# Scanning all tokens tile by tile, with each tile's experts beside the next tiles' scans

**Trace summary.** One profiled execution on the slowest core, in us unless ns is written; L12 is line 12 of the kernel. 1 busy time (PEld: TensorE's weight loads), 2 busy tenths in 40 slices (PEclk: granted clock), 3 DMA queues, 4 the chain that ended last, 5 costly groups with the idle time before them and its releaser, 6 DMA issues.

```text
span 207.7 us, 3238 instructions; the slowest of 8 cores (203.9 to 207.7 us)
## 1 busy us (share of the span) xinstructions
PE 179.6 (86%) x1023; PEld 123.7 (60%) x1023; DVE 167.2 (80%) x321; ACT 102.2 (49%) x263; POOL 100.1 (48%) x94
## 2 busy tenths in 40 slices
PE   4895598858979999966989989996999699999990
PEld 1453343313354543643658867775887599999990
DVE  5469899999999899669799999999979965352323
ACT  2179596699429975404222233332213256666660
POOL 7308405867747577431545746792554563031001
PEclk9999955555555555585599999999599879999998
DMA  5002039120000068000000000000000000000000
GB/s 85 24 19 27 14 55 319 54 24 0 0 0 11 17 168 231 21 12 0 3 0 0 0 0 3 2 2 3 13 2 0 3 0 0 17 2 0 16 0 13
DMA packets 9465, 6.02 MB, mean 29 GB/s; under 512 B 2264, under 2 KB 8424, under 8 KB 9448
## 3 DMA queue, kind: packets, MB, share of 16 engines
q1 hardware_dynamic: 9448, 5.82, 11.4%
HBM read 4.96 MB, written 0.46 MB: 26 GB/s over the span
## 4 chain that ended last, share of the span: by engine, by line
PE 34%; DVE 21%; issue 12%; ACT 4%; DVEq 0%; POOLq 0%; POOL 0%; ACTq 0%
DVE state L1056 9%; PE h_bank L858 7%; PE drive L778 6%; PE y_bank L871 6%; DVE term L1072 5%; PE misc L820 5%; PE c_rows L797 3%; ACT decay L615 3%; PE drive L871 2%; PE drive L858 1%; DVE attn_shift L1094 1%; PE c_rows L858 1%; DVE ffn_acc L1143 1%; DVE gate_p L1116 1%; PE misc L838 1%
## 5 line engine op out<-in xcount | busy, mean ns | idle before, releaser
L528 POOL TENSOR_TENSOR y_acc<-y_acc,term 128x512 f32<-128x512 f32 x56 | 71.1, 1272 | 37.8 <-DVE term L1072 37.4
L1056 DVE TENSOR_TENSOR_SCAN state<-decay,drive 128x512 f32<-128x512 f32 x64 | 77.6, 1213 | 4.2 <-PE drive L778 3.4
L778 PE MATMUL drive<-b_spread,u_rows 128*128 128x128 bf16 x256 | 55.1, 406 | 9.6 <-DVE state L1056 5.9
L649 ACT ACTIVATE hidden<-h_bank,late 128x128 f32<-128x128 f32 x96 | 30.7, 364 | 50.4 <-PE h_bank L858 50.1
L615 ACT ACTIVATE decay<-delta,a_neg 128x252 f32<-128x252 f32 (+1 forms) x88 | 45.4, 591 | 9.1 <-DVE state L1056 7.4
L778 PEld LDWEIGHTS drive<-b_spread,u_rows 128*128 128x128 bf16 x256 | 33.8, 154 | 23.6 <-DVE state L1056 15.2
L1072 DVE TENSOR_TENSOR term<-state,c_rows 128x512 f32<-128x512 f32 x56 | 37.2, 664 | 0.0
L858 PE MATMUL h_bank<-z2T,w_up 128*128 128x128 f32 x192 | 34.8, 308 | 0.0
L797 PE MATMUL c_rows<-c_sb,chunk_rows 12*128 12x512 bf16 (+1 forms) x64 | 32.5, 507 | 1.2 <-DVE term L1072 1.2
L858 PEld LDWEIGHTS h_bank<-z2T,w_up 128*128 128x128 f32 x192 | 27.8, 208 | 5.5 <-issue 3.1
L871 PE MATMUL y_bank<-w_down,hidden 128*128 128x128 f32 x192 | 27.1, 287 | 1.2 <-DVE ffn_acc L1143 0.8
(11 more groups left out here) (153 smaller groups left out, 173.3 us busy)
## 6 DMA issues: line engine op xcount, KB each, us to landing
w_up<-in_W SPq DMA_DIRECT2D x1, 2048.0 KB
w_down<-in_W SPq DMA_DIRECT2D x8, 256.0 KB
b_spread<-b_rep SPq DMA_DIRECT2D x48, 8.0 KB
x_in<-in_x SPq DMA_DIRECT2D x2, 128.0 KB, 3.2
out<-z_tok SPq DMA_DIRECT2D x4, 64.0 KB, 1.6
c_parts_dram<-cb_part SPq DMA_DIRECT2D x2, 96.0 KB, 2.4
c_sb<-c_parts_dram SPq DMA_DIRECT2D x6, 32.0 KB
late<-in_late SPq DMA_DIRECT2D x1, 160.5 KB, 3.7
```

The costliest lines, as they stand in the source:

```text
L528: nc.gpsimd.tensor_tensor(sums, sums, term[:, a % TERM_RING, :, :], ALU.add).then_inc(term_added, 1)
L649: nc.scalar.activation(hidden[:, unit % HIDDEN_RING, :], up_bank(unit)[:, 0:P], ACT.Gelu, bias=b_up[:, e, k:k + 1]).then_inc(hidden_ready, 1)
L778: last = nc.tensor.matmul(to[:, n, :, :], u_rows[:, h * HBLOCKS + q, :], b_spread[k][:, :, q, first:first + GROUP], start=True, stop=True)
L1056: nc.vector.tensor_tensor_scan(state[:, i % STATE_RING, :], decay[:, decay_slot(h, g), w, :, :].rearrange("p n t -> p (n t)"), drive[i % 2 ...
```

**Old kernel.**

| | us |
|---|---|
| time, median of 3 | 209.53 (209.21 to 210.54) |
| profiled execution, its time | 209.48 |
| its span (slowest core, 3) | 207.7 |
| TensorE matmul busy | 179.6 |
| VectorE busy | 167.2 |
| ScalarE busy | 102.2 |
| GpSimd busy | 100.1 |

**Computes.**

```python
x = x + _layernorm(attn(_layernorm(x)))        # x: (8, 512, 128)
x = x + _layernorm(ffn(_layernorm(x)))

# attn: a state-space scan that starts anew in each chunk of 64 tokens; 128 channels d, 64 states n
xn = _rmsnorm(x, norm_w)
delta_lo, Bs, Cs = split(xn @ x_proj_w.T, [8, 8 + 64])
delta = softplus(delta_lo @ dt_proj_w.T + dt_proj_b)
def step(h, inp):
    dt, bt, ct, xt = inp
    h = exp(dt[..., None] * A) * h + dt[..., None] * bt[:, None, :] * xt[..., None]
    return (h, einsum('mdn,mn->md', h, ct))
out = (y + xn * D) @ out_proj_w.T

# ffn: all 8 experts are computed for each token, the two with the highest gate are summed
gate = softmax(flat_x @ w_gate.T)
cw = (one_hot(topk_idx, 8) * topk_scores[..., None]).sum(axis=1)
h = gelu(einsum('td,edh->teh', flat_x, W1) + b1, approximate=False)     # 8 x 128 x 512
y = einsum('teh,ehd->ted', h, W2) + b2
out = einsum('ted,te->td', y, cw)
```

**Change tried.** All steps go tile by tile: all eight groups of a tile's two chunks, then the next tile. Tiles are complete after steps 15, 31, 47 and 63. The decays of tile 0's groups 0 to 3 and of tile 1's are instructions of 126 columns, those of groups 4 to 7 are made for tiles 0 and 1 together (252 columns), and those of tiles 2 and 3 together (252). Each tile's experts have a start of their own, steps 23, 48, 60 and 78, with three units a step while scans run and two after. ScalarE makes the decays of tiles 2 and 3 in two parts: two groups before tile 0's gelus, six after them from step 34, with a table load on each side. The buffers that lay in the experts' down weights move, and those weights are loaded earlier. The skip product becomes one instruction. An expert's sum is added one step after it is started instead of two, and ahead of the step's product.

```diff
-TOGETHER = (7, 4)
+TOGETHER = (0, 0)
...
+def decay_runs():
+    half = GROUPS // 2
+    runs = [(0, 1, g) for g in range(half)]
+    runs += [(0, 2, g) for g in range(half, GROUPS)]
+    runs += [(1, 1, g) for g in range(half)]
+    return runs + [(2, 2, g) for g in range(GROUPS)]
+RUNS_FIRST = len(RUNS) - GROUPS + 2
...
+FREE_TILE = TILES - 1
+LATE_UNITS = FREE_TILE * UNITS
...
+            for e in range(EXPERTS):
+                sp.dma_start(w_down[:, e, :, :], W2[e].rearrange("(k p) d -> p k d", p=P)).then_inc(ffn_loaded, 16)
             sp.wait_ge(b_rep_ready, 4)
             sp.wait_ge(drive_shown, last_use(0, 0) + 1)
             spread(1, 0)
-            sp.wait_ge(u_turned, CHUNKS)
-            for e in range(EXPERTS):
-                sp.dma_start(w_down[:, e, :, :], W2[e].rearrange("(k p) d -> p k d", p=P)).then_inc(ffn_loaded, 16)
...
+            def decays(r, n):
+                j, many, g = RUNS[r]
+                chunk = j % HTILES * TCHUNKS
+                if n == 0 and j >= HTILES:
+                    act.wait_ge(scanned, STEP_OF[0, g, HCHUNKS - 1] + 1)
+                nc.scalar.activation(decay[:, g, chunk:chunk + many * TCHUNKS, n, 1:CHUNK],
+                                     delta[:, j * P:(j + many) * P].rearrange("p (w t) -> p w t", t=CHUNK)[:, :, 1:CHUNK],
+                                     ACT.Exp, scale=a_neg[:, g * GROUP + n:g * GROUP + n + 1]).then_inc(decay_ready, 1)
...
             for i in range(LAST):
...
+                for j, s in slots_at(i):
+                    if s < UNITS:
+                        gelu(j * UNITS + s)
+                if i == DECAYS_AT:
+                    nc.scalar.preload_act_table_set("natural_log_exp_and_others")
+                if DECAYS_AT <= i < DECAYS_AT + len(RUNS) - RUNS_FIRST:
+                    for n in range(GROUP):
+                        decays(RUNS_FIRST + i - DECAYS_AT, n)
+                if i == DECAYS_AT + len(RUNS) - RUNS_FIRST:
+                    nc.scalar.preload_act_table_set("gelu_and_others")
...
+                if i <= STEPS:
+                    product(i - 1)
                 for j in range(TILES):
                     for e in range(EXPERTS):
                         if i == add_at(j, e):
                             add_expert(j, e)
-                if i <= STEPS:
-                    product(i - 1)
...
-ATTEND_AT = (31, 41, 57, 67)
+ATTEND_AT = (17, 33, 49, 67)
...
-Z2_AT = (34, 46, 64, 77)
+Z2_AT = (21, 37, 53, 77)
...
-WEIGHTS_AT = (39, 55, 67, 81)
+WEIGHTS_AT = (25, 41, 57, 81)
...
-SLOTS_FROM = 36
-SLOTS_BESIDE, SLOTS_ALONE = 8, 2
-ADD_LAG = 2
-def first_slot(i):
-    beside = (min(i, STEPS) - SLOTS_FROM) * SLOTS_BESIDE // 4
-    return min(max(beside + max(i - STEPS, 0) * SLOTS_ALONE, 0), SLOTS_ALL)
+DECAYS_AT = 34
+SLOTS_FROM = (23, 48, 60, 78)
+SLOTS_BESIDE, SLOTS_ALONE = 3, 2
+def first_slot(j, i):
+    since = SLOTS_FROM[j]
+    beside = max(min(i, STEPS) - since, 0) * SLOTS_BESIDE
+    alone = max(i - max(since, STEPS), 0) * SLOTS_ALONE
+    return min(beside + alone, UNITS + DOWN_LAG)
+ADD_LAG = 1
```

More of the change, by code:

```diff
@@ L67 @@
 ADDS_BEFORE = [sum(g > 0 for _, g, _ in ORDER[:i]) for i in range(STEPS)]
[L70 to L82, removed]
+def decay_runs():
[4 more added lines that the diff above has]
+    return runs + [(2, 2, g) for g in range(GROUPS)]
+RUNS = decay_runs()
+RUN_OF = {(j + n, g): r for r, (j, many, g) in enumerate(RUNS) for n in range(many)}
+RUNS_FIRST = len(RUNS) - GROUPS + 2
 STATE_RING = 3
@@ L113 @@
 DOWN_LAG = 3
-SLOTS_ALL = TILES * UNITS + DOWN_LAG
-LATE_UNITS = HTILES * UNITS
-LAST_SLOTS = [(q + 1) * KT - 1 + DOWN_LAG for q in range(TILES * EXPERTS)]
+FREE_TILE = TILES - 1
+LATE_UNITS = FREE_TILE * UNITS
+LAST_SLOTS = [(e + 1) * KT - 1 + DOWN_LAG for e in range(EXPERTS)]
 WARM = (5, 5, 5, 8, 4)
@@ L176, in sandwich_kernel @@
         w_down = sb("w_down", [P, EXPERTS, KT, DIM])
-        scratch = w_down[:, :, :, :].rearrange("p e k d -> p (e k d)")
         b_down = sb("b_down", [EXPERTS, DIM])
@@ L203, in sandwich_kernel @@
         skipT = xnT
[L204 to L208, removed]
+        soft_pos = x_mid[:, :, :].rearrange("p j d -> p (j d)")
+        soft_abs = zn_tok[:, :, :].rearrange("p j d -> p (j d)")
         delta = sb("delta", [P, TOK])
@@ L222, in sandwich_kernel @@
         c_sb = sb("c_sb", [HALVES * C_ROWS, STATE, CHUNK], BF16)
-        decay = sb("decay", [P, DECAY_SLOTS, HCHUNKS, GROUP, CHUNK])
+        decay = sb("decay", [P, GROUPS, HCHUNKS, GROUP, CHUNK])
         state = sb("state", [P, STATE_RING, GROUP * CHUNK])
@@ L226, in sandwich_kernel @@
         y_acc = [sb(f"y_acc{h}", [P, GROUP, HTOK]) for h in range(HALVES)]
+        late_sums = y_acc[1][:, :, :].rearrange("p n t -> p (n t)")
+        u_slots = late_sums[:, 0:2 * TOK].bitcast(BF16).rearrange("p (q s t) -> p q s t", s=SLOTS, t=BLOCK)
+        b_slots = late_sums[:, 2 * TOK:4 * TOK].bitcast(BF16).rearrange("p (q s t) -> p q s t", s=SLOTS, t=BLOCK)
         warm = state[:, 0, :].bitcast(BF16)[:, 0:GROUP * CHUNK]
@@ L255, in experts_bank @@
         def experts_bank(j, e):
-            return drive[0] if j >= HTILES and e % 2 else y_bank
+            return drive[0] if j >= FREE_TILE and e % 2 else y_bank
         def up_bank(unit):
@@ L599, in u_rows_of, with skip @@
                                h_bank[w % 2][:, :]).then_inc(u_rows_ready, 1)
[L601 to L617, removed]
+            def skip():
+                act.wait_ge(z_turned, 1)
+                act.wait_ge(u_ready, 2)
+                nc.scalar.activation(skipT[:, :], y_bank[:, :], ACT.Copy, scale=const["d_skip"]).then_inc(skip_ready, 1)
+            def decays(r, n):
[6 more added lines that the diff above has]
+                                     ACT.Exp, scale=a_neg[:, g * GROUP + n:g * GROUP + n + 1]).then_inc(decay_ready, 1)
             act.wait_ge(w_dt_shown, 1)
@@ L660, in start_acc @@
                 nc.scalar.copy(ffn_acc[:, j % ACC_RING, :], close_bank(j)[:, 0:DIM]).then_inc(acc_started, 1)
-            for d in range((GROUPS + TWICE) * GROUP + 1):
+            for d in range(RUNS_FIRST * GROUP + 1):
                 for w in range(HCHUNKS):
@@ L684, in _ @@
                 if d == SKIP_AFTER:
[L686 to L689, removed]
+                    skip()
+                if d == (len(RUNS) - GROUPS) * GROUP:
                     act.wait_ge(delta_ready, 2)
[L692 to L696, removed]
+                if d < RUNS_FIRST * GROUP:
+                    decays(*divmod(d, GROUP))
             nc.scalar.preload_act_table_set("gelu_and_others")
@@ L700, in _ @@
                 for j in range(TILES):
-                    if i == Z2_AT[j] and j > 0:
+                    if i == Z2_AT[j]:
                         turn_z2(j)
@@ L706, in _ @@
                         start_acc(j)
-                for s in slots_at(i):
-                    if s < TILES * UNITS:
-                        gelu(s)
+                for j, s in slots_at(i):
[8 more added lines that the diff above has]
+                    nc.scalar.preload_act_table_set("gelu_and_others")
         @block.tensor
@@ L751, in turn_u, with turn_z @@
                 last.then_inc(u_turned, 1)
-            def turn_z(h):
-                pe.wait_ge(z_ready, h + 1)
+            def turn_z():
+                pe.wait_ge(z_ready, HALVES)
                 pe.wait_ge(b_rep_ready, 2 * HALVES)
-                for n, j in enumerate(tiles(h)):
-                    last = nc.tensor.transpose((y_bank, misc)[h][:, n * P:(n + 1) * P], z_tok[:, j, :], ident)
+                for j in range(TILES):
+                    last = nc.tensor.transpose(y_bank[:, j * P:(j + 1) * P], z_tok[:, j, :], ident)
                 last.then_inc(z_turned, 1)
@@ L804, in attend @@
                     if n == 0:
-                        pe.wait_ge(skip_ready, HALVES)
+                        pe.wait_ge(skip_ready, 1)
                         if j == TILES - 1:
@@ L865, in down @@
                 if k == 0:
-                    wait_for(pe, expert_added, j * EXPERTS + e - (1 if j > HTILES or j == HTILES and e > 0 else 0))
-                    if j == HTILES and e == 1:
+                    wait_for(pe, expert_added, j * EXPERTS + e - (1 if j == FREE_TILE and e > 0 else 0))
+                    if j == FREE_TILE and e == 1:
                         pe.wait_ge(scanned, STEPS)
@@ L913, in _ @@
                         turn_u(1, w)
-                for h in range(HALVES):
-                    if i == TURN_Z_AT[h]:
-                        turn_z(h)
+                if i == TURN_Z_AT:
+                    turn_z()
                 for j in range(TILES):
@@ L929, in _ @@
                         show_bias(j)
[L931 to L934, removed]
+                for j, s in slots_at(i):
+                    if s < UNITS:
+                        up(j * UNITS + s)
+                for j, s in slots_at(i):
                     if s in LAST_SLOTS:
                         for k in range(KT):
```

(50 more changed lines are left out.)

**After the run.** Run time went up by 14.3%.

The changed kernel takes 240.19 us (238.52 to 247.93, 4 runs) against 209.75 us (209.21 to 210.54, 4 runs) of the kernel before beside it: a ratio of 1.1425, 95% interval 1.1327 to 1.1522. The run of 247.93 us, in which most cores were granted less clock than in the others, is not in the ratio. The loss of 30 us lies wholly in the scans, and the experts left behind them did not get shorter.

The account below looks back on a forecast made before the run. Scans paced by VectorE, then the remaining experts paced by TensorE, were taken to set the end: 209.5 - 8 + 5 + 3 - 3 + 1 = 207.5, leaned to 206.5 us, range 200 to 214.

Parts of the forecast that it names:

- Three units are near TensorE's limit: In scan steps with experts, three units instead of two put 1.35 us beside drive and row broadcast; 3 us charged, clock included.
- a shorter stretch of low clock: On TensorE, the shorter stretch at the lower clock level gives back 3 us against the 3 us charged.
- units moved out of the tail: Tail after the last scan: 76 of 128 units issued by then instead of 56; twenty fewer are worth 9 us.
- 8 us expected: Tail: gain counted for twenty fewer units, the last tile's chain just covered by tile 2's 20 remaining units.
- The price of a unit: Expert matmuls in the tail at full clock: 1.79 us per expert of one tile (four units), so 0.45 us a unit.
- the stall: ScalarE, six decay groups held back until step 34 with a 1.3 us table load: one stall of about 1 us.
- the 59 forecast: ScalarE's decays in all: 160 calls make 59 us where 88 made 45; most of it hides.
- VectorE's extra work: VectorE before the last scan: five more expert additions, one more tile to finish, one more gate; 5 us.
- The way to the other side: Scans: three units at lower clock delay drives, scans end 15 us later, 215 us; slower by over 1% had 0.26.

**Why the prediction was wrong.**

**Main cause.** The experts were packed into spans with three units to a scan step, and TensorE cannot do three beside a step in the time VectorE needs for it; the lower clock, which lasted longer with three, about doubled the cost. With two units a step takes 1.95 us at full clock (2.4 GHz), which is what VectorE needs for its scan, product and share of additions; with three, a step that ends an expert takes 3.01 us at full clock, 2.8 us in the mean of four steps, and 5 us at half (1.2 GHz). Giving the kernel before three units a step instead of two, with the same 56 units issued by the last scan and the same tail, took it from 210.35 to 224.81 us. Giving the changed kernel two instead of three, with 62 units instead of 76 before the last scan, took it from 240.19 to 221.49 us.

How much is rate and how much is clock shows in the two stretches that carry the changed kernel's experts, scans 23 to 35 and 48 to 63. Together they take 63.6 us in the kernel before and 66.9 us in the changed kernel with two units a step. With three they take 75.9 us in a run with idle matmuls added, on a core whose clock was at 0.97 and 0.96 there, and 88.2 us on the slowest core of the changed kernel, where the clock was at 0.50 from 73 to 99 us and at 0.53 from 148 to 161. So of the 25 us that they grew, about 12 are there at nearly full clock, 3 of them with two units a step as well, and about 12 come with the lower clock.

**"Three units are near TensorE's limit": the step that failed.** The prediction added 1.35 us of expert work to the drive and the row of C, called the sum near the limit, and charged 3 us in all for it and the clock, less 3 us for a shorter stretch of low clock. So this term stood at nothing where 25 us were measured. The prediction never made the sum for one step: from one start to the next, 0.64 us for the drives, 0.31 for the row, 0.95 for two ups and the wait for a bank, and 1.11 for the third up and the downs come to the 3.01 that the trace shows. The wait is one that a price per unit cannot show: the third up product needs an up bank back from ScalarE, and with two banks TensorE's weight loads stand still for 0.43 us each time, its matmuls for 0.24. Scans 23 to 35 took 41.1 us instead of 26.8, and scans 48 to 63 took 47.1 instead of 36.8.

**Where the hidden capacity went.** The gain was booked as units moved out of the tail. In the kernel before, the steps from 36 on carried their two units almost for nothing. In the changed kernel the steps 35 to 47 carry none, as tile 1's have to wait for their span, and TensorE is busy 23 of 33 us there. So 24 units were taken out of free places and set into dear ones. An estimate from these rows, all at full clock: 12 units in six steps of 1.95 us take 11.7 us; in four steps of 2.8 us and two empty ones of 1.7 us they take 14.6. Twenty units fewer in the tail at 0.45 us each could not pay for that.

**The clock.** The prediction saw that experts would begin at the lower clock and set the cost off against a shorter stretch of low clock later. Instead it stayed low for most of the first span and the start of the second, where the kernel before had it up after about 5 us of experts. Its size is shown by the run with two idle matmuls added to most of steps 8 to 22 and to steps 36 to 47: there a core granted 0.912 on average had a span of 220.8 us and one granted 0.853 had 232.8; the slowest core of the changed kernel, granted 0.771, had 238.6. At full clock the steps still took 3 us, and the span of 220.8 us was 13 us above the 207.7 of the kernel before, but only 2.3 above the 218.5 of the changed kernel with two units a step, whose tail is longer. So the excess over two units a step is for the most part paid through the lower clock. Why the clock rose later with three units a step (about 15 us behind the first unit instead of 5 in the kernel before) stays open. The Trainium skill says of this clock (TensorE: Matmul & The Clock Gate, "Part 1: The HAM clock gate") that it follows how busy the engine has recently been. The page's two levels, 1.2 and 2.4 GHz, agree with this trace. The busy time of the profile's records does not tell them apart here: the records fill 25.49 of the 26.00 us at 0.50, and 13.82 of the 15.00 us behind them at 1.00.

**The tail: 8 us expected, none measured.** It went from 42.0 to 41.2 us although it holds 52 units instead of 72. The price of a unit was read from rows of units that write to four banks in turn; the change lets tile 2's last 20 use only two, and an expert then takes 2.32 us, not 1.79. The last tile's gate product stands in TensorE's order where its input isn't there, 3.01 us of idle time, and a stretch at lower clock follows it. With four banks for those units and the gate product two steps later, the kernel took 234.29 us and the tail 36.0: most of the expected gain exists and had been turned into new waits.

**ScalarE: the stall was small, as forecast.** 160 decays took 58.6 us in all instead of 45.4, within half a microsecond of the 59 forecast, and their price per length held. The forecast was one stall of 1 us from the six groups held back: cutting them to one column per chunk shortened scans 35 to 48 by 0.5 us, from 33.1 to 32.6, and the time by 2.6 us, which is not clear of noise. The Trainium skill (ScalarE: Activation LUTs, "What ACT_TABLE_LOAD costs") gives about 1283 ns for a table load and a further 1380 ns or so for the drain; the loads here show 1.28 us, and the first decay starts 0.01 us behind one (113.58 to 114.87 us), so no such drain shows behind it.

**VectorE's extra work.** 5 us were booked for additions, one more tile to finish and one more gate. Its busy time from the first scan to the last product grew from 133.0 to 142.4 us, but some of those instructions hold waits (1.18 us for the one column of attn_shift at 121.30 us), so this is an upper bound; with two units a step it was 138.0 us, which fits the 5. Its waits grew more, from 8.4 to 30.0 us, nearly all for TensorE. Most of them stand ahead of additions, which the change put in front of the product and the next scan; but the longest, 5.00 us, held back one scan by 3 us and not the one behind it, which waited for its drive, and the kernel before lost its 15 us with three units a step although its additions stand behind the product. Even with two units a step the changed kernel is 11 us slower than the kernel before: 3.2 us of its span fall before scan 23, where tile 0 is now closed, 6.3 in the scans behind it and 1.7 in the tail. The extra additions and the closings of tiles at the lower clock are the likeliest part of that; no run took them apart.

**The way to the other side.** The prediction named it, three units a step at the lower clock holding up the drive matmuls, and gave it 215 us. The mechanism was right and the size was not: the scans ended 31.7 us later instead of 15 and the tail gave back 0.8 us instead of 8. It took the lower clock as the condition; on the core with its clock up in both spans the scans still ended 17 us later, at 182.7 instead of 165.7, of which 9 are there with two units a step as well.

**What to carry to other kernels.**

Where one engine's work hides beside another's steps, write down what the hiding engine does in one step, from start to start of its own rows, with the waits for banks, before changing how much it carries: up to the pacing engine's time a unit costs nothing, and beyond it every unit lengthens each step by its full price and its waits. Filling some steps beyond that and leaving others empty is worse than an even rate, even if fewer units are left at the end. A price read in one stretch, such as the tail's 0.45 us a unit, holds only where the same banks and the same clock hold.

**What the runs showed of the hardware that was not expected.**

TensorE was granted half its clock for 26 us in which its records show it busy 98% of the time (25.49 of 26.00 us), with many short waits between matmuls. In the kernel before it rose about 5 us behind the first unit, with two units a step; with three units a step in that same kernel, about 15 us behind it.

One program with the same idle matmuls on eight cores was granted mean clocks from 0.843 to 0.912, and the cores' spans follow them closely, from 220.8 us at 0.912 to 232.3 at 0.843 and 232.8 at 0.853.
